# Recurrent layer: the order of two waits ahead of the scan and ahead of the h_hi operation on VectorE

### Which function is being tuned?

```python
def step(carry, xs):
    h, c = carry
    xi_t, xf_t, xg_t, xo_t = xs
    i_t = jax.nn.sigmoid(xi_t + h @ V_i)
    f_t = jax.nn.sigmoid(xf_t + h @ V_f)
    g_t = jnp.tanh(xg_t + h @ V_c)
    o_t = jax.nn.sigmoid(xo_t + h @ V_o)
    c_new = h * c + i_t * g_t
    h_new = o_t * jnp.tanh(c_new)
    return ((h_new, c_new), h_new)
```

### What does the change do?

The two waits ahead of the scan change places, and so do the two ahead of h_hi. The conditions are the same, and no operation is added, removed or moved.

```diff
                     between(t)
+                    dve.wait_ge(t_ig, 2 * t + 2)
                     dve.wait_ge(c_done, t + 1)
-                    dve.wait_ge(t_ig, 2 * t + 2)
                     nc.vector.tensor_tensor_scan(cells, keep_i[:, :, :].rearrange("p b k -> p (b k)"),
                                                  g_hc[:, :, :].rearrange("p b k -> p (b k)"), 0.0,
                                                  ALU.mult, ALU.add).then_inc(c_new, 1)
+                    dve.wait_ge(t_c, t + 1)
                     dve.wait_ge(t_o, t + 1)
-                    dve.wait_ge(t_c, t + 1)
                     nc.vector.scalar_tensor_tensor(out=h_hi[:, :], in0=gate_o[:, :],
                                                    scalar=1.0, in1=tc[:, :], op0=ALU.add,
                                                    op1=ALU.mult).then_inc(hi_done, 1)
```

### What did one profiled run look like?

One profiled execution on the slowest core, in us unless ns is written; L12 is line 12 of the kernel. 1 busy time (PEld: TensorE's weight loads), 2 busy tenths in 40 slices (PEclk: granted clock), 3 DMA queues, 4 the chain that ended last, 5 costly groups with the idle time before them and its releaser, 6 DMA issues.

```text
span 1303.8 us, 26846 instructions
## 1 busy us (share of the span) xinstructions
PE 972.3 (75%) x8347; PEld 701.1 (54%) x8348; DVE 729.7 (56%) x2743; ACT 435.6 (33%) x1663; POOL 298.3 (23%) x292
## 2 busy tenths in 40 slices
PE   0830899988878977875597855498999988888960
PEld 0310677766656655554464333365777666666640
DVE  5889466655646655544754898632333334455325
ACT  1710423224522225322356543132333332233320
POOL 1057000000000000000000003677772076000676
PEclk9975655655555555555598968698999999899995
DMA  6000240000000000000000240232332233111443
GB/s 166 1 0 0 116 200 2 2 2 2 2 2 2 2 2 2 2 2 1 2 0 1 74 136 19 67 102 92 102 102 75 57 92 95 42 46 51 118 128 95
DMA packets 81517, 65.23 MB, mean 50 GB/s; under 512 B 12675, under 2 KB 75014, under 8 KB 80518
## 3 DMA queue, kind: packets, MB, share of 16 engines
q1 hardware_dynamic: 65440, 44.33, 11.1%
q0 software_dynamic: 8192, 16.79, 4.5%
q10 hardware_dynamic: 7782, 2.77, 0.9%
HBM read 30.82 MB, written 33.03 MB: 49 GB/s over the span
## 4 chain that ended last, share of the span: by engine, by line
PE 50%; DVE 18%; ACT 10%; issue 9%; POOL 9%; DVEq 2%; DMA 1%; SPq 1%; ACTq 0%; POOLq 0%
PE ps L1399 11%; PE ps L1566 7%; PE ps L1549 7%; PE ps L1340 5%; DVE ps L949 4%; PE ps L1557 4%; POOL x_slots L439 4%; DVE h_hi L954 3%; ACT keep_i L567 3%; ACT ps L576 3%; POOL nrm L451 3%; POOL cols L451 2%; PE ps L1470 2%; PE ps L1447 2%; PE ps L1461 2%
## 5 line engine op out<-in xcount | busy, mean ns | idle before, releaser
L439 POOL DMA_INDIRECT x_slots<-nrm,slot x128 | 124.0, 968 | 723.1 <-DVE slot L1130 684.7
L1176 DVE TENSOR_TENSOR hid<-ps,hid 128x512 f32<-128x512 f32 x156 | 107.8, 691 | 159.8 <-PE ps L1549 103.0
L1399 PE MATMUL ps<-h_hi,Vp 128*128 128x32 f16 x2295 | 108.4, 190 | 90.3 <-DVE h_hi L954 90.1
L1566 PE MATMUL ps<-hid 128*128 x1248 | 168.5, 279 | 2.9 <-DVE y_out L1183 2.9
L1549 PE MATMUL ps<-hid,x_T 128*128 x312 | 170.4, 630 | 0.1
L1399 PEld LDWEIGHTS ps<-h_hi,Vp 128*128 128x128 bf16 x2295 | 83.4, 106 | 146.9 <-DVE h_hi L954 145.0
L1566 PEld LDWEIGHTS ps<-hid 128*128 128x128 f32 x1248 | 154.9, 195 | 3.7 <-issue 3.7
L640 ACT ACTIVATE hid<-ps 128x512 f32<-128x512 f32 x156 | 93.1, 597 | 188.1 <-PE ps L1557 188.1
L1340 PE MATMUL ps<-cols,Ux 128*128 128x128 f32 x384 | 149.6, 492 | 0.0
L949 DVE TENSOR_TENSOR_SCAN ps<-keep_i,g_hc 128x64 f32<-128x64 f32 x256 | 76.8, 300 | 126.6 <-ACT g_hc L570 124.4
L1557 PEld LDWEIGHTS ps<-ident,hid 128*128 128x128 f32 x624 | 78.0, 145 | 99.8 <-issue 69.3
(11 more groups left out here) (215 smaller groups left out, 1456.7 us busy)
## 6 DMA issues: line engine op xcount, KB each, us to landing
x_in<-x_slots SPq DMA_DIRECT2D x156, 64.0 KB
y_slots<-y_out SPq DMA_DIRECT2D x156, 64.0 KB
x_slots<-hid SPq DMA_DIRECT2D x6, 1344.0 KB, 13.0
rows<-x SPq DMA_DIRECT2D x8, 512.0 KB, 10.1
hid<-L_ffn_W SPq DMA_DIRECT2D x16, 256.0 KB, 5.2
out<-rows SPq DMA_DIRECT2D x10, 256.0 KB
hid<-L_ffn_b SPq DMA_DIRECT2D x1, 2048.0 KB, 9.7
x_slots<-nrm,slot POOLq DMA_INDIRECT x128, 2.2
```

Source lines behind the costliest of these rows:

```text
L439: nc.gpsimd.indirect_dma_start(x_slots[n], bass.IndirectOffsetOnAxis(ap=slot[:, k, g:g + 1], axis=0), nrm[:, g, :], None).then_inc(scatter ...
L1176: nc.vector.tensor_tensor(h_pre[:, v, :], ps[:, v, :], b1e[:, bass.ds(e * F, F)], ALU.add).then_inc(biased, 1)
L1399: mm = nc.tensor.matmul(ps[:, bank0 + k, col:col + B], Vp[:, part, k * P:(k + 1) * P], h[:, :], start=False, stop=True, skip_group_check=True)
L1566: last = nc.tensor.matmul(ps[:, 6, 0:D], h_T[:, v, j * P:(j + 1) * P], w2e[:, bass.ds(e * F + j * D, D)], start=(j == 0), stop=(j == J - 1))
```

### How fast was the old version?

| | before |
|---|---|
| time, median of 3 runs | 1304.97 us (1302.19 to 1304.99) |
| profiled execution: time, span | 1305.85 us, 1303.8 us |
| busy: TensorE, VectorE, ScalarE, GpSimd | 972.3, 729.7, 435.6, 298.3 us |
| granted TensorE clock, mean | 0.742 |
| scans (L949), first and last start | 152.5 and 632.2 us, 256 of them, 300 ns each |
| VectorE idle ahead of the scan, released by g_hc (L570) | 124.4 us, 239 times |
| VectorE idle ahead of h_hi (L954), released by the tanh (L576) | 82.1 us, 256 times |

### Faster or slower?

New time over old: 0.9735, so faster.

| | before | after |
|---|---|---|
| time, median | 1304.49 us (1302.19 to 1304.99) | 1269.58 us (1268.43 to 1270.37) |
| span of the profiled execution | 1303.8 us | 1266.4 us |
| scans (L949), first and last start | 152.55 and 632.18 us | 150.73 and 597.27 us |
| time between them | 479.6 us | 446.5 us |
| usual distance of two scans | 1.87 to 1.88 us | 1.73 to 1.74 us |

The ratio is 0.9735 (95% interval 0.9718 to 0.9752): 34.9 us less, where 21 were forecast. The profiled executions differ by 37.4 us, and 33.1 us of that lie between the first and the last scan. The number of instructions (26846) is as before.

What follows compares the result with a forecast made beforehand. The prediction took a serial chain of small operations, about 1.88 us a step, to bound the kernel. Gains of 1 us (48 steps) and 21 us (208 steps), less 1 us, made 21 us less: 1284 us, between 1275 and 1297.

Steps and rivals of the forecast that it cites:

- the gain in each place: Ahead of the scan and of h_hi, each swap gives back about 0.05 us; 256 steps at most 26 us.
- the price of a wait that goes with its operation: At h_lo, which has one wait: a wait carried by the instruction costs 0.04 us after hid ends.
- the 208 steps that the prediction counted in full: Recurrent steps other than the 48 that also project inputs; they were to give 21 us.
- The steps bounded by TensorE: In 48 of the first 64 steps, which also project inputs, TensorE has hardly any slack: 0.02 us each, 1 us.
- The term that came out right by luck: Steps with long VectorE work ahead of the scan, where only h_hi gains: 1 us taken off.
- The record's line: Ahead of the scan only the late wait, L948 (t_ig), has a queue record; swapped, the early wait becomes the record.
- the case against it: An instruction held with its wait starts later: 0.03 us more in each place, 512 times, 1320 us; chance of slower 0.04.

### Why the kernel became faster, and by more than forecast

**The cause.** The recurrent layer is one serial chain, and in two places of each step VectorE waits for a signal of ScalarE. Of two waits ahead of an operation, the first in the program goes with the operation and the second becomes a record of its own in VectorE's queue. With the late wait second, the record could be finished only after the signal, and the operation came behind it: 0.03 us to the record, 0.02 in it, 0.04 to the start. With the late wait first, the record is done early (the one ahead of h_hi ends at least 0.40 us before the tanh does, in all 256 steps) and the operation starts 0.02 us after the signal. A steady step fell from 1.87 to 1.73 us. With the scan's waits alone swapped the kernel took 1286.8 us, with those of h_hi alone 1284.3, with both 1269.6, against 1302 to 1305 before. With a third wait, also early, the record ahead of h_hi stayed on the early side but was 85 ns long instead of 21, and the scans took 446.4 us from first to last against 446.5. So it is the place of the record on the late side of the signal that cost the time.

The Trainium skill (Perfetto Trace Analysis, section "Identifying Dependency Chains") says that instructions which wait on several engines may have EventSemaphore instructions put ahead of them for the additional conditions. The trace agrees, with 256 EVENT_SEMAPHORE records at the line of the second wait in each place, though ahead of h_hi both signals come from one engine, ScalarE. The same page's section "Per-engine timelines" has the sequencer itself hold for a sequencer-only instruction, while an instruction of VectorE or ScalarE waits in a queue and leaves the sequencer free to decode on. If the wait record is an instruction of the first kind, the 0.09 us against 0.02 agree with that.

**The step that was off: the gain in each place.** The prediction took 0.04 us as the price of a wait that goes with its operation, from h_lo, which waits for hid, the operation of VectorE just ahead of it; it subtracted this from the 0.09 us that pass with a record, and so had 0.05 us of gain in each place. The two figures come from different views of the profile, which differ by 0.01 to 0.02 us for the same hand-over. The 0.09 us stand in the chain of waits, and there the hand-over from hid to h_lo takes 0.02 us (353.21 to 353.23 in a step of before in which it is on the chain), as does the one from the scan to the tanh (510.42 to 510.44). The 0.04 us were read in the timeline of before, and there the gap ahead of h_hi, behind a record, is 0.11 us (510.44 and 0.18 give 510.62):

```profile
510.44 0.18 ACT L576 ACTIVATE ps<-ps 128x32 f32<-128x32 f32 x1 [0.35 <-DVE ps L949]
510.73 0.19 DVE L954 SCALAR_TENSOR_TENSOR h_hi<-gate_o,ps 128x32 f16<-128x32 f32 x1 [0.32 <-ACT ps L576]
```

Either view alone gives 0.07 us for each place, and that is what the change gave back: as medians of the 256 steps, from recorded end to recorded start, the gap ahead of the scan fell from 101 to 32 ns and that ahead of h_hi from 102 to 32, while hid to h_lo stayed at 35. So h_lo was a good model for the price, but read in the wrong view. The gain in a step is then 0.14 us instead of 0.10: some 8 us over the 208 steps that the prediction counted in full. By that its sum would have been 29 us less, about 1276, still over the 1269.6 measured.

**The steps bounded by TensorE were sized about rightly, but were others.** In 48 of the first 64 steps the prediction expected 0.02 us each, for want of slack on TensorE. Where TensorE is the limit, a step fell from 1.87 to 1.84 or 1.85 us, so 0.03 or 0.02. But only 35 of the first 64 steps were of that kind. In nine of the others TensorE ran at the upper of its two clock levels: from 156.3 to 169.5 us, in eight of them, the granted clock was 1.00 (2.4 GHz), two weight loads of the input projection took 0.30 us, and the steps took 1.71 or 1.72 us; from 178.5 to 195.0 us it was 0.50 (1.2 GHz), the same loads took 0.50 us, and the steps 1.84 or 1.85. The first 64 steps gave 5.9 us, not 2.6. Their mean granted clock was 0.57 before, 0.63 after, and between 0.63 and 0.71 in the other kernels of this study; how much of the rise the change brought about stays open.

**A term that was missing.** Seven steps of before were 0.10 to 0.36 us longer than the rest, about 2 us in all. In four of them 0.40 us instead of 0.04 passed between the wait record and its operation, in three h_hi started as usual and one of the two operations behind it, hid or h_lo, was late. With the scan's waits alone swapped the five steps around h_hi stayed long, and with those of h_hi alone the two at the scan; with both there are none. In these runs, then, such a delay reached the chain only where the record was late. What causes it was not shown.

**The term that came out right by luck.** 1 us was taken off for steps with long VectorE work ahead of the scan. The two steps with the longest such work (0.68 us) take 1.73 and 1.74 us after the change, like their neighbours, so the reason did not hold. But nine steps behind the first 64 are bounded by TensorE too and end at 1.84 or 1.85 us; at 0.11 us each this is 1 us.

**What these add up to.** Between the first and the last scan there are 255 steps: as an estimate from these rows, 211 at 0.14 us, 44 bounded by TensorE at 0.03 and 2 us for the long ones make about 33 us, and 33.1 were measured. What is left lies outside the scans, where nothing was changed. There the profiled executions take 820 to 824 us in the six kernels, with the kernel before at 824.2 and the full change at 819.9; this looks like scatter between executions, which was not tested.

**What held.** The record's line told which of the two waits was separate, and so the direction; the case against it, that an operation which holds its wait starts later after the signal, did not occur in any of the kernels.

### What carries over to other kernels?

Where an operation on a serial chain has several waits, write the one whose signal comes last first, so that the others are settled while the engine waits anyway. The profile shows whether this is worth doing: a queue record at the line of a later wait, in the chain of waits between a signal and the operation that it releases, is time paid in each round. And subtract two gaps only when both are read in the same view: here the chain of waits put 0.02 us between hid and h_lo, the timeline 0.04.

### What did the runs show of the hardware?

Two additional waits ahead of one operation share one record: with three waits there were 256 records of 545 or 85 ns, not 512 of 21. A late signal caught by such a record with two conditions cost 0.08 us, about as with one (0.09). A wait that goes with an operation of VectorE cost nearly the same whether the signal came from another engine (32 ns from the recorded end of the tanh to the recorded start of h_hi) or from VectorE itself (35 ns from hid to h_lo). And now and then, in seven steps of before, VectorE was 0.10 to 0.36 us late behind such a record, at its operation or at one behind that. These were the same steps in the kernels with one place swapped, and none was long where both records are handled early. The cause is open.
